# A Fourier map tower: layer 0 from three channels, channels on partitions, and quarters in the first inverse

## The diff under test

The first stage is gone. The three input channels (and a row of ones) are transformed instead: `turn_px`, `lead_w`, `lead_h` work on the coordinates of a whole chunk, two groups at a time, in the last layer of the chunk before it (ahead of the loop for the first chunk), and `expand` makes the 32-channel spectra in `S` from them by ten products with a constant matrix. The pointwise product of layer 0 is one with `fc0` folded in (`px_w`). From there on x stands with channels on partitions (4 blocks of 32), so the pointwise product is 512 columns wide on 32x32 tiles, and the inverse along the width has `V` as its stationary operand and `inv_w` as the moving one. Slots work on half a group, four `ga` banks at once. x is turned by transposes straight into `x_T`, by copies of VectorE and ScalarE; GpSimd copies nothing. The last layer turns nothing. The first group's inverse along the height uses the same 64x64 quarters as the other groups.

```diff
@@ TensorE, the parts of a layer
+                def expand():
+                    pe.wait_ge(pool_cleared, N_POOL)
+                    ev_free(0)
+                    passed()
+                    for kg in range(KG):
+                        for i in range(2):
+                            ps = ga_tile() if i else ev_tile()
+                            r = slice(HALF * i, HALF * i + NLEAD + 1)
+                            pe.matmul(ps[:, 0:NG * 2 * KR], fc0_m[r, kg, :],
+                                      F0[r, :, :, :].rearrange("p g l k -> p (g l k)"), start=True, stop=True)\
+                                .then_inc(ga_ready if i else ev_ready, 1)
...
-                def inverse_w_and_pointwise(g, v_at, behind=None):
...
-                    for i in range(NB // 2):
-                        pair = ga_pair()
-                        for bp in range(2):
-                            for bc, ps in enumerate(pair):
-                                r, n0 = HALF * bc, H * bp + 16 * i
-                                pe.matmul(ps[HALF * bp:HALF * bp + HALF, :], inv_w[r:r + KR, :],
-                                          V[r:r + KR, n0:n0 + 16, :].rearrange("p n c -> p (n c)"),
-                                          start=True, stop=True)
-                        for s in range(8):
-                            for bc, ps in enumerate(pair):
-                                r = HALF * bc
-                                for bp in range(2):
-                                    col = (8 * i + s) * P + HALF * bp
-                                    last = pe.matmul(ps[HALF * bp:HALF * bp + HALF, HALF * s:HALF * s + HALF],
-                                                     x_X[r:r + HALF, g, col:col + HALF], pw_rhs[r:r + HALF, :],
-                                                     start=False, stop=True, skip_group_check=True)
...
+                def slot(layer, g, cl, v_at):
+                    taken(v_at)
+                    passed()
+                    ga_free(n["ga"] + J - 1)
+                    passed()
+                    banks = [ga[(n["ga"] + b) % N_GA] for b in range(J)]
+                    n["ga"] += J
+                    def image(turn):
+                        for b0 in range(0, J, 2):
+                            for s in range(4):
+                                for bb in range(2):
+                                    im = bb ^ turn
+                                    r = slice(HALF * im, HALF * im + KR)
+                                    for half in range(2):
+                                        n0 = H * cl + 16 * (b0 + bb) + 4 * s + 2 * half
+                                        col = P * s + HALF * im
+                                        last = pe.matmul(banks[b0 + bb][HALF * half:HALF * half + HALF, col:col + HALF],
+                                                         V[r, n0:n0 + 2, :].rearrange("p n c -> p (n c)"), inv_w[r, :],
+                                                         start=turn == 0 and s == 0, stop=True, skip_group_check=True)
+                                    if turn and s == 3:
+                                        last.then_inc(ga_ready, 1)
+                        return last
+                    image(0).then_inc(first_images, 1)
+                    for a in range(J):
+                        for b, ps in enumerate(banks):
+                            r = slice(CH * b, CH * b + CH)
+                            if layer == 0:
+                                pe.matmul(ps[CH * a:CH * a + CH, :], px_w[r, J * cl + a, :], px[r, g, :],
+                                          start=False, stop=True, skip_group_check=True)
+                            else:
+                                pe.matmul(ps[CH * a:CH * a + CH, :], pw_w[r, layer, :], x_X[r, g, cl, a, :],
+                                          start=False, stop=True, skip_group_check=True)
+                    done = 2 * (NG * layer + g) + cl + 1
+                    pe.wait_ge(first_images, chunk * (2 * NG * LAYERS) + done)
+                    passed()
+                    image(1)
+                    return n["ga"] - J
...
+                def middle_group(layer, g, v_at):
+                    more = g + 1 < NG
+                    x_at = [slot(layer, g, 0, v_at)]
+                    d_at = turn_d(g + 1) if more else None
+                    ahead = 0 if more else TURN_X // 2
+                    for i in range(ahead):
+                        turn_x(g, i, x_at)
+                    x_at.append(slot(layer, g, 1, v_at))
+                    for i in range(ahead // 2, TURN_X // 2):
+                        turn_x(g, 2 * i, x_at)
+                        turn_x(g, 2 * i + 1, x_at)
+                        xt_at = here()
+                        if more and i < TURN_X // 2 - 1:
+                            inverse_h_pair(layer, d_at, i)
+                    y_at = forward_w(xt_at)
+                    v_at = inverse_h_pair(layer, d_at, INV_T // 2 - 1) if more else None
+                    forward_h(layer, y_at)
+                    return v_at
@@ TensorE, the order of the last layer's group
-                    d_at = inverse_w_and_pointwise(g, v_at, behind)
...
-                    x_at.append(turn_x(g, range(TURN_X // 2), written))
                     fc1(0)
+                    wx_at = turn_px(chunk + 1, g) if g < 2 else None
                     if more:
-                        inverse_h_pair(d_at, 0, shared=False)
-                    x_at.append(turn_x(g, range(TURN_X // 2, TURN_X), written))
+                        inverse_h_pair(layer, d_at, 0, shared=False)
+                    y_at = lead_w(wx_at) if g < 2 else None
                     if more:
-                        inverse_h_pair(d_at, 1, shared=False)
+                        inverse_h_pair(layer, d_at, 1, shared=False)
                     fc1(1)
+                    if g < 2:
+                        lead_h(y_at)
@@ TensorE, the order of a chunk
-                    v_at = inverse_h(turn_d(0))
...
+                expand()
+                for layer in range(LAYERS):
+                    mix(layer)
+                    taken(here())
                     passed()
+                    d_at = turn_d(0)
+                    for i in range(INV_T // 2):
+                        v_at = inverse_h_pair(layer, d_at, i)
@@ VectorE (ScalarE likewise for its half)
-                        take(x_X[:, g, BC * i:BC * i + BC], ev_tile()[:, :])
+                    take(x_T[:, :, 16 * i:16 * i + 16], ev_tile()[:, :].rearrange("p (k c) -> p c k", c=CH))
```

More of the change, by code:

```diff
@@ new lines, in dft_constants, with tile_counts @@
+        inv_w[n0:n0 + M] = (a * cos / 8).T[mixed_modes()]
+        inv_w[n0 + M:n0 + KR] = (-a * sin / 8).T[mixed_modes()]
+    mask = np.zeros((P, M))
+    for r in (0, 64):
+        mask[r:r + CIN * M] = np.repeat(np.eye(M), CIN, 0)
+        mask[r + CIN * M, 0] = 1.0
+    return np.concatenate([np.eye(P), fwd_w, *fwd_h.reshape(4, P, DFT_N), mask, *inv_h, inv_w], 1).astype(np.float32)
+def tile_counts():
+    at, e, g = {}, 0, 0
+    for layer in range(LAYERS):
+        if layer == 0:
+            e, g = e + KG, g + KG
+        at["mix_from", layer] = (e, g)
+        e, g = e + 5, g + 5
+        at["mix", layer] = (e, g)
+        e, g = e + 3 + INV_T // 2, g + 2 + INV_T // 2
+        for grp in range(NG):
+            more = grp + 1 < NG
+            g += J
+            at["slot", layer, grp, 0] = (e, g)
+            e += TURN_D if more else 0
+            ahead = 0 if more or layer == LAYERS - 1 else TURN_X // 2
+            e, g = e + ahead // 2, g + ahead // 2 + J
+            at["slot", layer, grp, 1] = (e, g)
+            if layer < LAYERS - 1:
+                e, g = e + (TURN_X - ahead) // 2, g + (TURN_X - ahead) // 2
+                e, g = (e + INV_T // 2, g + INV_T // 2) if more else (e, g)
+                e += FWD_W + FWD_H
+            else:
+                e += INV_T if more else 0
+                if grp < 2:
+                    e += 4
+                e, g = e + 1, g + G1_T
+            at["group", layer, grp] = (e, g)
+    at["chunk"] = (e, g)
+    return at
@@ L171, in fno_program @@
[L171 to L184, removed]
+        AT = tile_counts()
@@ L185, in phases, with chunks @@
+        EV_CHUNK, GA_CHUNK = AT["chunk"]
+        MIX_V = 5
+        def chunks(eng, run):
             with eng.Fori(0, nchunk) as chunk:
[L186 to L190, removed]
+                run(chunk, chunk * EV_CHUNK + LEAD_EV, chunk * GA_CHUNK)
+        zeroed_pool = [
+                       S[:, :, :, :, :].rearrange("p a g b k -> p (a g b k)")]
@@ L191, in fno_program @@
+        zeroed_dve = [fc0_t.rearrange("p a b -> p (a b)"), fc0_rows, inv_h[:, :, :].rearrange("p a b -> p (a b)"),
                       fc2_lhs[:, :, :].rearrange("p a b -> p (a b)"), dc_bias[:, :, :].rearrange("p a b -> p (a b)"),
[L192 to L222, removed]
@@ L251, in _, with load_px @@
```

(195 more changed lines are left out.)

603 lines of the change are left out of this document (240 added, 363 removed).

## The computation

```python
x = coords @ fc0_w + fc0_b                     # 3 -> 32 channels
x = jnp.transpose(x, (0, 3, 1, 2))
for sw, cw, cb in ((sw0, cw0, cb0), (sw1, cw1, cb1), (sw2, cw2, cb2), (sw3, cw3, cb3)):
    x1 = _spectral_conv(x, sw)                 # rfft2, 20x20 modes mixed by sw, irfft2
    x2 = jnp.einsum('bchw,oc->bohw', x, cw) + cb[None, :, None, None]
    x = _gelu(x1 + x2)
x = jnp.transpose(x, (0, 2, 3, 1))
x = _gelu(x @ fc1_w + fc1_b)                   # 32 -> 64
return (x @ fc2_w + fc2_b)[..., 0]             # 64 -> 1
```

## Where the time went without the edit

| what | value |
|---|---|
| time, median of 3 runs | 6109.01 us (6098.14 to 6116.59) |
| span of the profiled execution | 6111.6 us |
| TensorE matmul (PE) busy | 5471.1 us, 90% of the span, 119157 instructions |
| TensorE weight load (PEld) busy | 4101.2 us, 67% |
| VectorE (DVE) busy | 2831.3 us, 46% |
| ScalarE (ACT) busy | 2626.4 us, 43% |
| GpSimd (POOL) busy | 1102.3 us, 18%, 1045 instructions |
| mean granted TensorE clock | 0.957 of full speed |
| DMA | 85.90 MB, mean 14 GB/s |

### One profiled run, no edit

How to read it: one execution, slowest core, us unless ns; L and a number is a source line. 1 busy time by engine, 2 the same in 40 slices (tenths; PEclk the granted TensorE clock), 3 DMA queues, 4 the chain that set the end, 5 groups by cost and what they waited for, 6 DMA issues and landing times. The chain is left out here.

```text
span 6111.6 us, 273580 instructions
## 1 busy us (share of the span) xinstructions
PE 5471.1 (90%) x119157; PEld 4101.2 (67%) x119157; DVE 2831.3 (46%) x4407; ACT 2626.4 (43%) x4958; POOL 1102.3 (18%) x1045
## 2 busy tenths in 40 slices
PE   8999999999899989989989998999999788888888
PEld 6876788677767776777677767876787443434343
DVE  4443444344434443444344434443444484848484
ACT  3334433533353335333533353334334464747473
POOL 4220322032202221222222122212221000000000
PEclk9999999999999999999999999999999798989898
DMA  2111111111111120111012102111110100000000
GB/s 35 15 14 15 20 15 15 16 19 15 15 17 18 15 25 9 16 23 17 10 14 25 14 10 25 15 15 15 17 16 4 23 1 8 1 8 1 4 1 4
DMA packets 442900, 85.90 MB, mean 14 GB/s; under 512 B 437336, under 2 KB 437608, under 8 KB 441544
## 3 DMA queue, kind: packets, MB, share of 16 engines
q1 hardware_dynamic: 439624, 67.23, 9.0%
q10 hardware_dynamic: 2048, 0.53, 0.0%
HBM read 63.51 MB, written 4.23 MB: 11 GB/s over the span
## 5 line engine op out<-in xcount | busy, mean ns | idle before, releaser
L218 POOL COPY x_T<-x_X 128x512 f32<-128x512 f32 x1024 | 1073.1, 1100 | 3548.3 <-ACTq L810 3371.0
L805 ACT ACTIVATE x_X<-ga 128x512 f32<-128x512 f32 x1280 | 751.2, 597 | 1117.5 <-PE ga L469 930.6
L658 DVE COPY x_X<-ev 128x512 f32<-128x512 f32 x640 | 438.1, 688 | 842.9 <-PE ev L488 793.6
L469 PEld LDWEIGHTS ga<-pw_rhs,x_X 64*64 64x64 f32 x32768 | 598.5, 135 | 283.6 <-issue 281.6
L658 DVE COPY V<-ev 104x512 f32<-104x512 f32 x608 | 411.1, 689 | 618.8 <-PE ev L435 459.6
L500 PEld LDWEIGHTS ev<-dft_consts,x_T 128*64 128x64 f32 x16384 | 579.7, 137 | 46.4 <-issue 45.6
L500 PE MATMUL ev<-dft_consts,x_T 128*64 128x80 f32 x16384 | 602.2, 234 | 7.0 <-POOL x_T L218 3.9
L469 PE MATMUL ga<-pw_rhs,x_X 64*64 64x64 f32 x32768 | 591.5, 218 | 9.5 <-issue 8.2
L461 PE MATMUL ga<-V,inv_w 40*64 40x512 f32 x4096 | 552.2, 603 | 30.1 <-ACT V L773 27.9
L658 DVE COPY Y<-ev 128x400 f32<-128x400 f32 (+1 forms) x768 | 462.8, 603 | 223.0 <-PE ev L500 180.5
L658 DVE COPY D<-ev 128x512 f32<-128x512 f32 x576 | 362.0, 683 | 311.9 <-PE ev L407 309.5
(11 more groups left out here) (209 smaller groups left out, 8111.3 us busy)
## 6 DMA issues: line engine op xcount, KB each, us to landing
mix_w<-in_sw SPq DMA_DIRECT2D x128, 400.0 KB
coords<-in_coords SPq DMA_DIRECT2D x66, 96.0 KB, 2.1
maps<-Y SPq DMA_DIRECT2D x128, 16.0 KB
raw<-maps SPq DMA_DIRECT2D x8, 256.0 KB, 3.5
out<-out_t SPq DMA_DIRECT2D x8, 256.0 KB, 3.5
w<-in_w SPq DMA_DIRECT2D x3, 512.0 KB, 6.8
dft_consts<-in_dft ACTq DMA_DIRECT2D x1, 336.0 KB
fc_rhs<-in_fc_w SPq DMA_DIRECT2D x16, 0.4 KB
```

Source lines behind the costliest of these rows:

```text
L218: pool.tensor_copy(x_T[:, :, H * bc + h0:H * bc + h0 + 16].rearrange("p c (s n) -> p c s n", n=2), blocks.rearrange("p (s a n c) -> p a c ...
L469: last = pe.matmul(ps[HALF * bp:HALF * bp + HALF, HALF * s:HALF * s + HALF], x_X[r:r + HALF, g, col:col + HALF], pw_rhs[r:r + HALF, :], st ...
L658: dve.tensor_copy(dst, src).then_inc(ev_taken, 1)
L805: x_new = act.activation(blocks.rearrange("p (s a n) -> p s a n", s=8, a=2)[:, :, bc, :], ga[n % N_GA][:, :].rearrange("p (s n) -> p s n", ...
```

## On the chip

Run time went down by 2.4%.

The changed kernel took 5957.41 us (median of 4 runs, 5943.61 to 5985.25), the kernel before 6107.96 us: a ratio of 0.9755, 95% interval 0.9728 to 0.9781. It is faster by about 150 us, where 480 were forecast; 5957 lies above the range.

A forecast was written before the change was run, and what follows sets the result against it. The prediction took TensorE to bound the map part, some 4790 of the span's 6112 us. It summed 680 us saved less 200 given back to 480 net, forecasting 5630 us, range 5490 to 5780.

The forecast's parts named there:

- 680 us saved: Whole kernel: sum of the forecast's savings, 680 us, before what is given back.
- 200 given back: Whole kernel: 200 us lost again to waits for last copies, GELU less hidden in last groups, and the last layer.
- issuing nearly without a break: Map part: TensorE issues nearly without a break for some 4790 of 6112 us, other engines' copies hidden behind it.
- The first group's inverse on quarters: Each layer's first group, inverse along the height: quarters halve the streaming, 137 us for 32 stages, counted as 80 saved.
- The last layer's turns of x: Last layer: 256 tiles turned at 0.50 us go, 128 us; counted as 90 saved because they also covered GELU.
- 30 given back in this layer: Last layer: 30 us of the savings lost again.
- The first stage: Start of each of eight chunks: removing projection and forward transform saves 67.9 us each, 543 in all, net 450.
- what came in its place: Replacing the first stage: three-channel transform and ten expansion products with copies, 6 us each per chunk, some 95 in all.
- The slots: Width inverse and pointwise product swap instruction shapes; if these overlap, a group gains about half a us, 60 in all.
- the wait for the last copies into `x_T`: Before the next transform: it waits for the last copies, about 1 us in 96 groups.
- a middle layer's last group: A layer's last group has less to hide GELU behind, costing about 3 us in 24.
- The way to a slower kernel: All 256 slots: four GELUs laid bare, no short-product overlap, 640 us and more back, near 6150 us; slower: 0.03.

## Looking back

### Why the prediction was wrong

The direction was right, the size was not: 480 us forecast, 150 measured (6107.96 to 5957.41 us, ratio 0.9755). The main cause is that TensorE's time was counted in columns at the full clock, one piece at a time, while the clock that it is granted depends on which work is left. The removed and the halved whole-array work had kept it at 1.00; in the changed kernel it was at 0.5 for 110 us of a chunk's 574, before for 25 of 594 (summed over the clock's records in six chunks).

In numbers: a chunk's busy time of TensorE fell by 55.6 us (546.1 to 490.5), where 680 us saved in eight chunks would be 85. Its idle time rose by 35.4 (48.2 to 83.5), where 200 given back would be 25. So about 29 of the 40 us missing in a chunk lie in busy time. 70.6 us more of it than before ran at the lower level, where work can take nearly twice as long (four fc1 instructions, parted by transposes: 1.07 us at 1.00, 1.97 at 0.5); by that some 35 us at most are lost, an estimate. The other 10 us are idle time: TensorE did not go on issuing nearly without a break, as the forecast took for granted.

By stretch, in us saved (averages of six chunks, scaled to the whole kernel; the forecast's terms shared out in the same way):

| stretch | forecast | measured |
|---|---|---|
| the three middle layers | -63 | -269 |
| the last layer | +47 | -34 |
| between the last layer and the next mixing, and ahead of the first one | +495 | +447 |

- **The first group's inverse on quarters: +80 us forecast, a loss measured.** This is the step that failed worst. With whole products put back in the changed kernel, the ratio went from 0.9755 to 0.9623, 81 us faster; the kernel before with the quarters alone took 6228.41 us instead of 6102.86, 126 us slower. Against the forecast that is 161 to 206 us of the 330 missing. The streaming did halve: in one layer the first 128 quarters, at a clock of 1.00, took 2.40 us. Then the clock fell to 0.50, and the other 128 took 8.23 with a break of 2.92 (a break is idle time that nothing in the trace ended). With whole products in its place the same layer's inverse took 8.14, at 1.00 throughout. Over 24 layers the breaks are 2.25 us a layer, with the next mixing weights arriving at the same time. With that load issued later (kernel 5987.08 us) they were 0.66, and the inverse took 8.4 us a layer, as long as with whole products (8.4; 10.0 in the changed kernel). So the low clock took what the quarters save, and the breaks made it a loss. In the kernel before, the quarters also slowed the first group behind them, from 27.4 us to 29.6 in a middle layer, with 5.5 us of low clock in it instead of none.
- **The last layer's turns of x: +90 us forecast (and 30 given back in this layer), about 10 seen.** Its four groups took 113.2 us a chunk before and 117.7 after. The three-channel products that moved in were busy 5.8 us a chunk, so 111.9 without them: 10 us in eight chunks. The time of the turns was there: in the one chunk in which the clock did not fall, the third group took 27.9 us without them, at a clock of 1.00. In the other seven chunks it fell, and the group took 33.7 to 36.1 us. With 32 transposes put back in a block in each of the last two groups, without use for the result, the third group took 29.4 to 30.2 us in every chunk, and the kernel's ratio was 0.9766 (0.9742 to 0.9790), the same. In these two groups the turns were free, since they held the clock up; for the first two groups this was not tested.
- **The first stage: +450 us forecast, about 400 measured.** The stretch between the last layer and the next mixing went from 66.0 to 8.1 us, 405 us in the seven passages between chunks, and the one ahead of the first mixing from 88.5 to 46.1; the three-channel products in the last layers take back 47. The mechanism was right; what came in its place cost 14 us a chunk instead of 12, and ahead of the first chunk less came off. This is where the whole gain comes from.
- **The slots: +60 forecast, a loss measured.** A slot is the half of a group's inverse along the width with its pointwise product. Without a break and at the full clock it takes 3.3 us, so a group 6.5 instead of the 7.5 of a group before (both start to start in the trace), more than the half microsecond expected, and the 16 tiles overlap as hoped. But from its first product to the end of its last a slot took 4.1 us on average, a group 8.3 where it took 7.8 before: TensorE broke off in the slots 96 times with no releaser, 58 us, and part of them ran at the low clock.
- **Given back: 200 forecast.** The wait for the last copies into `x_T` was 96.8 us in 92 waits, as forecast (96), and a middle layer's last group got 2.8 us longer, 67 us in 24 (72 forecast). The range of 5490 to 5780 us had no term for the clock, and so was too narrow on the slow side.
- **The way to a slower kernel** that the forecast named, four GELUs laid bare in every slot for 640 us, did not come: the slots' waits for ScalarE were 65 us in all between 200 and 4600 us. By the forecast's own sum 640 on top of 5630 would have been 6270, not 6150.

The breaks have a regular end in the trace. Of 304 breaks of TensorE over 0.15 us without a releaser, between 200 and 4600 us of the changed kernel, 298 ended 1.2 to 2.0 us after a 16 KB packet of an instruction queue (q8) had landed; of the 378 other waits 49 did, and of moments taken at random 16%. In the first inverse it was 44 of 44. So TensorE most likely waited there for its own instructions, of which the first inverse has 256 instead of 64 and the slots of a group 320 instead of 288; no run tested this. In all these breaks were 255 us, against 130 in the kernel before.

On the clock, the Trainium skill, in TensorE: Matmul & The Clock Gate, Part 1, says that activity releases the throttle. The trace agrees where the work is whole-array: the clock came back during the transposes into `D`, before the inverse began, in 19 of 24 layers of the changed kernel, and with whole products behind them it stayed. It does not agree if activity is read as the busy time of the trace: with transposes set between the fc1 products, TensorE was busy 60.45 of 62.22 us at a mean clock of 0.62.

What stays open: which property of an instruction counts for the clock (rows used, tile, columns) was not taken apart, nor whether the breaks are waits for instructions, nor why the clock that was won in one place was in part lost in another.

### What to carry to other kernels

Before counting TensorE's work as saved, look at the granted clock in the stretch behind it: short whole-array products or transposes after a wait can pay for themselves by bringing the clock back, and quarters put there can lose although they stream half. Test such a swap by itself, as here on the kernel before: bundled with a change that gained some 400 us, its loss of 81 to 126 us was hidden. Where a weight load arrives, keep the instruction stream thin: in the first inverse 256 short products broke off, and 64 whole ones did not.

### What the runs showed of the hardware

- The granted clock stayed down while TensorE was busy: 0.62 and 0.60 in two groups with 97% busy time (60.45 of 62.22 us, 54.23 of 56.19), in products of 32 rows with whole-array transposes between them; the two took 118 us instead of 59.
- In the first inverse of a layer the clock fell again in all 19 layers, of 24, in which it stood at 1.00 when 256 quarters (40 rows used) began; with 64 whole products (104 rows) it fell in none of 20. It fell in quarters without a break too.
- The order of tiles decides the overlap: sixteen fc1 instructions on 32x64 tiles in a row took as little as 1.11 us; with two whole-array transposes after every four, each four took 1.07 us, both at the full clock.
- During a load of 12,864 packets under 512 B, 256 short instructions broke off for up to 2.9 us; 64 longer ones in the same place did not break at all.
- Of 304 breaks of TensorE without a releaser, 298 ended 1.2 to 2.0 us after a 16 KB packet of the instruction queue q8 had landed (16% of random moments do).
